# A decoder layer: cross attention's second pass with 128 columns of keys in place of 77

## What was changed

In the second pass of cross attention the stationary operand becomes 128 columns of the stacked keys, starting at the same column; what lies behind an item's 77 keys is the next item's keys, or, for the last, ones. The result then fills all 128 partitions of PSUM. The exponential still reads 77 rows and writes 77. The product with the values takes all 128 rows of the exponentials and of the values; in rows 77 to 127 the exponentials are those left by self attention, and the values are zero. The tiles of stacked keys grow from 308 to 360 columns, so the copies that fill them go to rows that no longer follow each other without a gap. No list of the order is touched.

```diff
--- before.py
+++ after.py
@@ -20,6 +20,8 @@
 MB = 2
 FEAT = 512
 LCTX = 77
+
+KEYS = (B - 1) * LCTX + P + 1
 EPS = 1e-5
 WARM = (14, 16)
 MASKED = -3.0e38
@@ -276,7 +278,7 @@
         cparts = sb("cparts", [P, NB, B * LCTX], BF16)
         qst = [sb(f"qst{n}", [P, HU, T], BF16) for n in range(NSTACK)]
         kst = [sb(f"kst{n}", [P, HU, T], BF16) for n in range(NSTACK)]
-        kcst = [sb(f"kcst{p}", [P, HU, B * LCTX], BF16) for p in range(2)]
+        kcst = [sb(f"kcst{p}", [P, HU, KEYS], BF16) for p in range(2)]
         vcomp = sb("vcomp", [P, 2, NT, H, D + 1])
         vctx = sb("vctx", [P, B, H, D + 1])
         vst = [sb(f"vst{n}", [P, NT, HU, 32]) for n in range(NV)]
@@ -507,7 +509,7 @@
                     sp.wait_ge(ctx_written, 16 * NPROD)
                     sp.wait_ge(c_clear, 2)
                     for g in range(4):
-                        sp.dma_start(flat(kcst[g // 2], g % 2), stack_source(cscratch, g)).then_inc(ctx_stacked, 16)
+                        sp.dma_start(kcst[g // 2][HALF * (g % 2):HALF * (g % 2) + KS, :, 0:B * LCTX], cscratch[D * g:D * g + D].rearrange("d r j t -> (d r) j t")).then_inc(ctx_stacked, 16)
                 elif what == "fstore":
                     b = event[1]
                     slot_used(sp, ("fdown", b, 1))
@@ -872,10 +874,10 @@
                     for head, kt, col in PCHUNKS[kind][c]:
                         j, e = head // 2, head % 2
                         rows = slice(HALF * e, HALF * e + KP)
-                        m = P if kind == "self" else LCTX
+
                         k = kst[n][rows, 2 * h + j, kt * P:kt * P + P] if kind == "self" else \
-                            kcst[p][rows, 2 * h + j, b * LCTX:(b + 1) * LCTX]
-                        mm = nc.tensor.matmul(slot[0:m, e, col - 512 * e:col - 512 * e + T - kt * P], k,
+                            kcst[p][rows, 2 * h + j, b * LCTX:b * LCTX + P]
+                        mm = nc.tensor.matmul(slot[:, e, col - 512 * e:col - 512 * e + T - kt * P], k,
                                               qst[n][rows, 2 * h + j, kt * P:T], start=e not in begun, stop=True,
                                               skip_group_check=True)
                         begun.add(e)
@@ -893,11 +895,11 @@
                             pe.wait_ge(masked, MASKS[("mask", u, n)] + 1)
                         else:
                             slot_used(pe, ("prob", u, n))
-                    m = P if kind == "self" else LCTX
                     for c in range(HU):
+
                         n, col = where[(c, kt)]
-                        mm = nc.tensor.matmul(oacc[32 * c:32 * c + 32, kt * P:T], vst[u % NV][0:m, kt, c, :],
-                                              prob[u % 2][0:m, n, col:col + T - kt * P],
+                        mm = nc.tensor.matmul(oacc[32 * c:32 * c + 32, kt * P:T], vst[u % NV][:, kt, c, :],
+                                              prob[u % 2][:, n, col:col + T - kt * P],
                                               start=(h == 0 and kt == 0), stop=True, skip_group_check=True)
                     if kt == (NT - 1 if kind == "self" else 0):
                         mm.then_inc(pv, 1)
```

## The program it belongs to

```python
def attention(q, k, v):                        # per batch and head
    s = einsum('bhqd,bhkd->bhqk', q, k) / sqrt(8)
    if causal: s = where(tril, s, -inf)        # self attention only
    return einsum('bhqk,bhkd->bhqd', softmax(s), v)

x = x + self_attention(layernorm(x))           # 512 keys, causal
x = x + cross_attention(layernorm(x), ctx)     # 77 keys from the context
x = x + ffn(x)                                 # bitlinear 128->512, gelu, bitlinear 512->128
```

## Where the time went without the edit

| | |
|---|---|
| time, median of 3 runs | 286.87 us (282.64, 286.87, 287.55) |
| profiled execution, its own time | 283.44 us |
| span of its trace | 281.7 us |
| granted TensorE clock, mean | 0.895 |

### Its profile

The page is one execution under the profiler, slowest core; times in us unless marked ns, Lnnn a source line. Parts: engine busy times, 40 slices in busy tenths (PEclk is TensorE's granted clock), DMA queues, the critical chain, the costliest instruction groups (busy, mean ns, idle before and its releaser), DMA issues.

```text
span 281.7 us, 6905 instructions
## 1 busy us (share of the span) xinstructions
PE 233.5 (83%) x2486; PEld 117.3 (42%) x2486; DVE 212.3 (75%) x428; ACT 177.7 (63%) x257; POOL 162.1 (58%) x349
## 2 busy tenths in 40 slices
PE   6766687999999889899999989999889993847444
PEld 2433453344545334454445333453432741524333
DVE  2885996899999956899897886789698333758251
ACT  2201145657757847787878978778897589164723
POOL 4898776455534843848746894387576224346140
PEclk9995999899999959999999999999985697595957
DMA  6797367242350700624031223421510010000011
GB/s 195 226 270 164 138 175 234 86 97 79 104 162 5 199 4 6 156 70 115 2 115 61 59 58 117 114 62 62 149 24 2 1 43 0 0 0 25 16 37 37
DMA packets 22561, 24.42 MB, mean 87 GB/s; under 512 B 4032, under 2 KB 19648, under 8 KB 22528
## 3 DMA queue, kind: packets, MB, share of 16 engines
q1 hardware_dynamic: 21376, 23.00, 29.1%
q10 hardware_dynamic: 1152, 0.98, 1.1%
HBM read 12.76 MB, written 10.96 MB: 84 GB/s over the span
## 4 chain that ended last, share of the span: by engine, by line
PE 40%; ACT 12%; DVE 12%; issue 9%; SPq 9%; POOL 8%; DMA 8%; ACTq 0%; DVEq 0%; POOLq 0%
PE oacc L899 11%; PE slot L878 7%; PE slot L847 5%; SPq L383 5%; DMA kst<-scratch 5%; DVE nmax L1097 4%; ACT prob L725 4%; PE slot L952 3%; ACT act L757 3%; POOL prob L627 2%; DMA scratch<-qp 2%; PE slot L855 2%; PE slot_single L780 2%; PE slot_single L807 2%; ACT sq L765 2%
## 5 line engine op out<-in xcount | busy, mean ns | idle before, releaser
L725 ACT ACTIVATE prob<-slot 128x1024 f32<-128x1024 f32 (+1 forms) x112 | 111.2, 1019 | 32.3 <-PE slot L878 31.1
L1097 DVE TENSOR_REDUCE nmax<-slot 128x2 f32<-128x768 f32 (+1 forms) x96 | 77.8, 863 | 12.3 <-PE slot L855 10.9
L899 PE MATMUL oacc<-prob,vst 128*32 128x512 f32 (+4 forms) x640 | 65.8, 497 | 1.0 <-POOL prob L627 0.7
L627 POOL TENSOR_SCALAR_AFFINE_SELECT prob<-prob 128x512 f32<-128x512 f32 (+1 forms) x80 | 44.1, 558 | 37.8 <-ACT prob L725 34.9
L847 PE MATMUL slot<-kst,qst 48*128 48x512 bf16 (+3 forms) x256 | 36.6, 314 | 6.5 <-DMA kst<-scratch 4.0
L878 PE MATMUL slot<-qst,kst 50*128 50x512 bf16 (+3 forms) x256 | 31.3, 309 | 2.5 <-ACT mrows L717 1.7
L855 PE MATMUL slot<-maskb,shiftb 64*128 64x128 bf16 (+1 forms) x512 | 29.0, 208 | 0.0
L1090 DVE TENSOR_REDUCE nmax<-slot 128x8 f32<-128x616 f32 x32 | 24.7, 793 | 5.6 <-PE slot L847 5.2
L855 PEld LDWEIGHTS slot<-maskb,shiftb 64*128 64x128 bf16 x512 | 24.3, 98 | 8.4 <-issue 1.7
L847 PEld LDWEIGHTS slot<-kst,qst 48*128 48x128 bf16 x256 | 12.8, 95 | 26.2 <-issue 9.5
L899 PEld LDWEIGHTS oacc<-prob,vst 128*32 128x32 f32 (+1 forms) x640 | 14.2, 109 | 14.7 <-issue 8.3
(11 more groups left out here) (189 smaller groups left out, 402.9 us busy)
## 6 DMA issues: line engine op xcount, KB each, us to landing
scratch<-qp SPq DMA_DIRECT2D x48, 128.0 KB, 2.2
qst<-scratch SPq DMA_DIRECT2D x32, 192.0 KB, 3.4
kst<-scratch SPq DMA_DIRECT2D x16, 192.0 KB, 4.1
scratch<-kp SPq DMA_DIRECT2D x18, 128.0 KB, 2.1
x_sb<-in_x SPq DMA_DIRECT2D x4, 256.0 KB, 4.3
qst<-mrows SPq DMA_DIRECT2D x64, 4.0 KB
out<-x_sb SPq DMA_DIRECT2D x4, 256.0 KB, 2.3
scratch<-kp ACTq DMA_DIRECT2D x6, 128.0 KB, 2.5
```

The source lines that it names most:

```text
L627: nc.gpsimd.affine_select(out=blocks, in_=blocks, compare_op=ALU.is_ge, fill=0.0, base=0, pattern=pattern, channel_multiplier=-1).then_inc ...
L725: nc.scalar.activation(prob[u % 2][0:rows, c, :], slots[SLOT[slot]][0:rows, :, :].rearrange("p e t -> p (e t)"), ACT.Exp).then_inc(slot_re ...
L899: mm = nc.tensor.matmul(oacc[32 * c:32 * c + 32, kt * P:T], vst[u % NV][0:m, kt, c, :], prob[u % 2][0:m, n, col:col + T - kt * P], start=( ...
L1097: last = nc.vector.tensor_reduce(nm[:, :, j, i], s[:, :, col:col + keys], AX.X, ALU.max, negate=True)
```

## Expected

TensorE was taken as the bound for most of cross attention, about 169 to 233 us. The terms -0.8 - 0.3 + 0.3 gave -0.8 us, so 286.1 us; predicted 286 us, 80% between 280.5 and 289.5, within 2% at 0.76.

## Timing with the edit

New time over old: 1.0111, so slower.

The changed kernel takes 284.90 us (median of 22 runs, 282.57 to 286.61), the kernel before 284.76 us in as many runs beside it (278.81 to 288.40). The ratio of the two is 1.0111, 95% interval 1.0074 to 1.0149. That ratio takes from each kernel only the runs within 1.5% of its own fastest, which leaves 8 of 22 of before, whose times spread more widely, and all 22 of the change; over all runs the means are 284.29 and 284.69 us. In four sessions the kernel before gave 97 runs with a mean of 284.41 us; against these the change is 0.28 us slower, with two standard errors of 0.68 us. So the change loses the low times of before, and on the mean no difference is to be seen.

The account below looks back on a forecast made before the run.

Parts of the forecast that it names:

- 0.8 us from narrower streaming: Cross attention, second pass: if half the 438 to 389 ns gap were the narrow form, 1.6 us busy, some 0.8 us of path saved.
- 0.3 us from the weight loads of the products: Cross attention: 64 weight loads, median 109 ns falling to 95 ns, 0.9 us mostly under running matmuls, at most 0.3 us saved.
- 0.3 us for the copies: Context-key copies around 92 us, in 616-byte runs instead of 2464-byte ones, could delay loads queued behind: 0.3 us charged.
- The time of a matmul goes by its streamed columns: Cross attention: matmul cost follows streamed columns; the value product takes a mean 660 ns with 77 rows and with 128.
- strongest way to another side: Around 208 to 222 us: fuller array counts as more activity, half-clock stretch disappears, giving back up to 7 us: 280 us.
- Self attention has slack in DMA: Self attention: 1 us more per copy could delay loads queued behind, but DMA slack there keeps the charge to 0.3 us.
- The start, put at nothing: Start of the kernel: the prediction has no term for it; its sum covers only second-pass streaming, weight loads and copies.

## Review

### Why the prediction went the wrong way

Forecast was 0.8 us less, within 2%: 0.8 us from narrower streaming and 0.3 us from the weight loads of the products, against 0.3 us for the copies. What was measured is a ratio of 1.0111 (1.0074 to 1.0149) over each kernel's lower runs, those within 1.5% of its own fastest, and 0.28 ± 0.68 us more on the mean of all runs.

The main cause of the slower lower runs is at the very start, far from cross attention, which the sum put at nothing without a reason. VectorE's first normalisation can be kept waiting behind GpSimd's clears, and the kernel then starts some 4 us late. The kernel before is spared this in part of its runs, the changed kernel hardly ever. With the clears moved out of the way in both kernels the same ratio is 0.998 ± 0.005, and with the late start forced on both it is 0.999 ± 0.005: the excess of 1.1% is gone either way. On the mean of all runs three effects nearly cancel: this loss, the gapped copies (each row of keys in four pieces), and a gain of the wide products (128 columns of keys, 128 rows of values):

```
wide products                          -2.06 +- 0.96 us   (half clock near 210 us: 10.2 to 13.7 -> 3.4 to 6.8 us)
gapped copies of the context keys      +1.03 +- 0.96 us   (TensorE's gap at 98 us: 2.2 -> 3.3 us)
runs that are no longer spared the
late start                             +1.3  +- 1.3  us   (7 us: VectorE behind GpSimd's clears)
sum                                    +0.3 us            measured +0.28 +- 0.68 us
```

Each term is uncertain by about 1 us, so that the sum comes this near to the measured difference is luck.

**The time of a matmul goes by its streamed columns, so the products cost nothing: right.** The value product of 512 columns takes a mean of 646 ns with 128 rows where it took 660 ns with 77 and with 128, and at full clock 603 ns before and after; the widened second pass takes 398 ns where it took 438.

**The products' own gain, 0.8 us from narrower streaming and 0.3 us from weight loads: wrong in its way, and right in sign by luck.** In the rows a second-pass product is shorter even at full clock (a median of 387 ns where it was 406; of the 49 ns between the means of 438 and 389 that the prediction laid to the half clock, 18 are there at full clock), but the path is not: 380 matmuls of cross attention at full clock, with 38 of the 64 second-pass products among them, took 37.5 to 37.8 us in five traces with narrow products and 37.5 to 37.6 us in five with wide ones. Yet there is a gain. With the clears kept apart from VectorE, the wide products alone brought 281.93 us down to 279.49 us, and with the gapped copies 282.58 down to 280.90 us, together 2.06 ± 0.96 us. It is in the granted clock. With narrow products the clock is at its lower level (0.5, 1.2 GHz) for 10.2 to 13.7 us near 210 us in five traces, with wide products for 3.4 to 6.8 us in five others; the 290 matmuls around it took 38.4 to 39.1 us and 36.2 to 37.4 us, a difference of the means of 2.2 us. The prediction had this as its strongest way to another side, at up to 7 us, with the stretch gone; the half clock is shortened and comes later, it does not disappear (with the clears apart it begins at 210.9 us with the wide products alone and at 207.1 us with the products of before). Ahead of the fall TensorE ran short score products of 77 columns between value products and was 5 to 6 us busy of 7, with waits of up to 0.4 us for VectorE and GpSimd, with either width. Which of the two widened products does it, and whether by the filled array or by the shorter weight load, no run shows.

The weight load of the second pass fell from a median of 109 to 93 ns, as forecast from the 95 ns of the first pass. The Trainium skill says in "TensorE: Matmul & The Clock Gate", section "Weight-path perf modes", that the fast load is on when there are 128 weights and the type is not FP32; the trace agrees, 77 columns load in 109 ns and 128 in 93.

**"Self attention has slack in DMA", so 0.3 us for the copies: wrong.** The copies of the keys are used at 149 us and are themselves early, but SyncE issues in one order, and behind the copies, at 93 us, stand the loads of the next pair of self attention, for which TensorE was already waiting 1.91 us before the change. Four copies took SyncE 1.92 us without gaps and 2.54 us with them (3.61 us in one trace), the loads behind them began later, and the gap of TensorE from one matmul's start to the next grew from 2.07 to 2.35 us (five traces) to 2.85 to 3.75 us (five traces). The cost on the mean, 1.03 ± 0.96 us, is too uncertain to rule out the 0.3 us by itself; what failed is the reason given for it. The page of before has the wait, at the first-pass products of self attention, for the keys that those loads bring (idle before 6.5 us, 4.0 of it for the loads):

```profile
L847 PE MATMUL slot<-kst,qst 48*128 48x512 bf16 (+3 forms) x256 | 36.6, 314 | 6.5 <-DMA kst<-scratch 4.0
```

**The start, put at nothing: wrong, and the main cause.** At 7.1 us VectorE's first normalisation meets GpSimd's string of clears, to which the change adds 104 words for each tile of keys. In the profiled run of before, VectorE came through between two clears and its four instructions took 1.83 us; in the profiled run of the change the first of them took 3.99 us, until the last clears; with the clears of the changed kernel cut back to the length of before it was 3.81 us. TensorE then sits idle for 3.27 us and falls to half clock (0.5 for 6.8 us from 11.5 us on), and its first 60 matmuls are through at 26.5 us and not at 22.4 us. All that follows is late by about 4 us until the clock near 210 us gives 2.8 us back in that pair of runs. Undisturbed the four take 1.11 us. When the clears were moved out of the way the kernel before gained 2.48 ± 1.03 us and the changed kernel 3.79 ± 1.28 us; when the normalisation was held behind the clears in every run, the kernel before lost 1.33 ± 1.27 us and the changed kernel 0.09 ± 1.18 us. These pairs of means differ by 1.2 to 1.3 us with an uncertainty of 1.7 us, so they alone do not show that the two kernels differ in this. The low times do: 16 of the 97 runs of the kernel before lie under 282.45 us, the lowest of the 24 runs with the start held late, and none of the 22 of the changed kernel. So the kernel before is spared in part of its runs, and the changed kernel hardly ever; that is where the low times went.

The Trainium skill, "SBUF — State Buffer", section "Who interferes with whom", says that VectorE's two-port modes, which `tensor_scalar` can enter, contend with GpSimd, and that whoever issues first has the shared ports for the whole instruction while the other fully blocks. The trace agrees on the blocking, but the wait of 3.99 us is far longer than the longest of GpSimd's instructions there (0.70 us): VectorE did not get in between them either.

**What stays open.** Why the changed kernel starts late as a rule was not found. With its clears cut to 616 words it gave no time below 283.02 us in ten runs (mean 284.36 us) and its trace a late start, so the length of the clears does not explain it alone. For the kernel before the length is not settled: with clears of 720 words the one trace starts late, and the five times of 281.97 to 283.15 us among its ten are little below the 282.52 to 282.99 us that it gives with the start held late. Both of these kernels have the larger tiles of the change, and what the size of the tiles does by itself was not separated. The share of spared runs is read from times, not from traces, of which there is one for each kernel, and a single time does not tell: the profiled run of the kernel before started early and took 283.44 us. Much of the spread is there with the start fixed as well, 279.46 to 284.31 us with the clears apart and 282.52 to 288.18 us with the start held late.

### What to carry to other kernels

A copy that is used late can still be on the path if it stands in a queue ahead of a load that an engine already waits for: look up what is issued behind it and whether that has a wait. Before a change of 1% is judged, look at the spread of the kernel's own times and at whether two engines meet by chance at its start: here that meeting is worth some 4 us (3.81 ± 1.52 us), more than anything else the change does, and moving the clears out of the way brings the kernel before from 284.4 to 281.9 us and, with the wide products and copies without gaps, to 279.5 us. A change of width that saves nothing on the path at full clock can still shorten a stretch at half clock.

### What the runs showed of the hardware

- At the same order and the same streamed columns the granted clock differed with the width of the products: near 210 us half clock for 3.4 to 6.8 us with 128 columns and rows (five traces), 10.2 to 13.7 us with 77 (five traces).
- A `tensor_scalar` of 128x128 in float32 on VectorE, 1.11 us for four when GpSimd is quiet, took 3.99 us for one beside eight clears of GpSimd that followed each other without a pause (it began after the first had begun); with two of these clears shortened from 0.70 to 0.61 us it took 1.16 us in one kernel (before) and 3.81 us in another (the change with short clears).
- SyncE needed a median of 425 ns to issue a copy of 48 rows in one piece each and of 603 ns where each row is in four pieces.
